# The last batch entry's store issued in two halves, over two engines' DMA queues

## The diff under test

SyncE stores only partitions 0 to 63 of the last entry. ScalarE, after its last GELU, waits for the same add as SyncE and stores partitions 64 to 127 through its own DMA queue, signalling a new semaphore. SyncE waits for that one as well before the program ends. The first entry's store stays whole on SyncE.

```diff
+        stored_by_scalar = sem("stored_by_scalar")
...
                 for b in range(B):
                     sp.wait_ge(y_ready, b + 1)
-                    sp.dma_start(out[b], x[:, b, :]).then_inc(stored, 16)
+                    rows = slice(0, P if b < B - 1 else P // 2)
+                    sp.dma_start(out[b, rows], x[rows, b, :]).then_inc(stored, 16)
                 sp.wait_ge(stored, 16 * B)
+                sp.wait_ge(stored_by_scalar, 16)
...
                         last.then_inc(gelu_done, 1)
+
+
+                act.wait_ge(y_ready, B)
+                act.dma_start(out[B - 1, P // 2:P], x[P // 2:P, B - 1, :]).then_inc(stored_by_scalar, 16)
```

## The computation

```python
x = attn_L0(x, ctx) + x                       # D = 16 channels for q and k
x = x + cross_attention(layer_norm(x), ctx, wq1, ..., bias_v1)   # 16 heads of 128
x = x + cross_attention(layer_norm(x), ctx, wq2, ..., bias_v2)
h = layer_norm(x, ln_mlp_scale, ln_mlp_offset)
h = gelu(h @ w_fc1 + b_fc1) @ w_fc2 + b_fc2   # 256 -> 1024 -> 256
return x + h
```

## Baseline

| | us |
|---|---|
| median of 3 runs | 157.26 |
| range of the 3 runs | 157.23 to 157.72 |
| the profiled execution's own time | 157.56 |
| its span on the slowest core (core 4) | 155.8 |
| spans of the eight cores | 154.8 to 155.8 |
| PE busy on core 4 | 151.6 (97%) |
| DVE busy | 107.5 (69%) |
| ACT busy | 97.3 (62%) |

### One profiled run, no edit

One profiled execution on the slowest core, in us unless ns is written; L12 is line 12 of the kernel. 1 busy time (PEld: TensorE's weight loads), 2 busy tenths in 40 slices (PEclk: granted clock), 3 DMA queues, 4 the chain that ended last, 5 costly groups with the idle time before them and its releaser, 6 DMA issues.

```text
span 155.8 us, 3270 instructions; the slowest of 8 cores (154.8 to 155.8 us)
## 1 busy us (share of the span) xinstructions
PE 151.6 (97%) x1176; PEld 144.8 (93%) x1176; DVE 107.5 (69%) x203; ACT 97.3 (62%) x250; POOL 74.9 (48%) x66
## 2 busy tenths in 40 slices
PE   7999999999999999999999999999999999999993
PEld 7778999999899998989999999999989999999992
DVE  0185779575566875899984693553788797757981
ACT  3289779366696788895274074369986793615430
POOL 1233844988559371729814310478992223301700
PEclk9999999999999999999999999999999999999999
DMA  5899979889368579978996034034000004400001
GB/s 124 198 333 316 319 146 284 284 271 284 113 165 229 152 107 269 254 203 208 322 222 170 0 139 137 0 137 135 6 0 0 0 4 90 179 4 2 0 0 67
DMA packets 8023, 22.87 MB, mean 147 GB/s; under 512 B 832, under 2 KB 2368, under 8 KB 7880
## 3 DMA queue, kind: packets, MB, share of 16 engines
q1 hardware_dynamic: 7464, 22.15, 50.3%
q10 hardware_dynamic: 544, 0.52, 1.3%
HBM read 22.15 MB, written 0.52 MB: 146 GB/s over the span
## 4 chain that ended last, share of the span: by engine, by line
PE 90%; DMA 5%; POOL 1%; ACT 1%; SPq 1%; issue 0%; DVE 0%
PE bank L438 28%; PE bank L591 14%; PE bank L426 14%; PE bank L557 9%; PE bank L581 9%; DMA raw<-w_all 5%; PE bank L618 5%; PE bank L568 4%; PE bank L626 4%; PE bank L532 1%; PE bank L539 1%; POOL wk_lo L301 1%; ACT wk_hi L655 0%; ACT qT L690 0%; PE bank L524 0%
## 5 line engine op out<-in xcount | busy, mean ns | idle before, releaser
L709 ACT ACTIVATE prob<-bank,nmax 128x129 f32<-128x129 f32 x64 | 22.7, 376 | 10.0 <-DVE nmax L837 8.5
L405 POOL TENSOR_TENSOR prob<-prob,rinv 128x512 f32<-128x512 f32 x16 | 17.8, 1118 | 22.8 <-DVE rinv L844 22.8
L301 POOL TENSOR_TENSOR wq_lo<-raw,wq_hi 128x1024 fp32r<-128x1024 f32 x6 | 14.3, 2385 | 11.5 <-ACT wq_hi L655 11.5
L301 POOL TENSOR_TENSOR wk_lo<-raw,wk_hi 128x1024 fp32r<-128x1024 f32 (+1 forms) x5 | 11.1, 2218 | 13.4 <-ACT wk_hi L655 13.4
L557 PE MATMUL bank<-kT,qT 128*128 128x129 f32 x128 | 16.9, 275 | 0.0
L581 PE MATMUL bank<-pT,v 128*128 128x128 f32 x128 | 16.9, 275 | 0.0
L301 POOL TENSOR_TENSOR wv_lo<-raw,wv_hi 128x1024 fp32r<-128x1024 f32 x6 | 14.3, 2386 | 4.4 <-ACT wv_hi L655 4.4
L837 DVE TENSOR_REDUCE nmax<-bank 128x2 f32<-128x258 f32 x32 | 12.8, 420 | 5.0 <-PE bank L557 4.7
L829 DVE SCALAR_TENSOR_TENSOR qT<-bank,bq_scaled 128x512 f32<-128x512 f32 x16 | 11.0, 686 | 7.5 <-PE bank L438 7.5
L581 PEld LDWEIGHTS bank<-pT,v 128*128 128x128 f32 x128 | 15.8, 191 | 0.2
L557 PEld LDWEIGHTS bank<-kT,qT 128*128 128x128 f32 x128 | 15.8, 191 | 0.2
(11 more groups left out here) (103 smaller groups left out, 382.4 us busy)
## 6 DMA issues: line engine op xcount, KB each, us to landing
raw<-w_all SPq DMA_DIRECT2D x33, 512.0 KB, 7.3
bv_less_bias_v<-bv_less_bias_v_rows SPq DMA_DIRECT2D x8, 256.0 KB, 7.0
v<-fc_in SPq DMA_DIRECT2D x1, 1024.0 KB, 5.0
raw<-w_all SPq DMA_DIRECT2D x2, 256.0 KB, 8.0
bo_rows<-bo_all SPq DMA_DIRECT2D x1, 384.0 KB, 6.9
cin<-ctx_in ACTq DMA_DIRECT2D x1, 256.0 KB, 3.6
x<-x_in ACTq DMA_DIRECT2D x1, 256.0 KB, 5.5
bv_less_bias_v_rows<-v SPq DMA_DIRECT2D x1, 256.0 KB
```

The lines of the kernel that those rows point to most:

```text
L301: eng.tensor_tensor(w_lo, src, w_hi.bitcast(f32), ALU.subtract).then_inc(lo_count((kind, n))[0], 1)
L405: pool.tensor_tensor(prob[:, u % 2, :, 0:P], prob[:, u % 2, :, 0:P], rinv[:, u % 2, :].unsqueeze(2).to_broadcast([P, HG, P]), ALU.mult).th ...
L709: last = act.activation(prob[:, u % 2, h, :], score_ps[half][:, j * TS:(j + 1) * TS], ACT.Exp, bias=nmax[:, u % 2, half, j:j + 1], accum_o ...
```

## Measured

New time over old: 1.0045, so close to no change.

With the change the kernel takes 158.12 us (median of 18 runs), against 157.35 us for the kernel before over its 18 runs. The ratio is 1.0045, with a 95% interval of 1.0028 to 1.0062: slower by 0.71 us (0.0045 x 157.35), and by at least 0.44 us. The ratio leaves out the executions that a lower granted clock of TensorE had lengthened, one of the change's 18 (160.21 us). The median of before was 157.26 us over its first three runs.

A forecast was written before the change was run, and what follows sets the result against it. The prediction took TensorE to bound the kernel until the last add. From 157.26 us it subtracted 0.07 us for the shorter issue, with data time and waits unchanged, giving about 157.2 us, range 156.9 to 157.6 us.

The forecast's parts named there:

- What bounds, and where the change acts: Whole kernel: TensorE bounds until the last add; the change reaches only the tail behind it, about 2.3 us.
- A half of 64 rows would take 0.27 us: Issue of the last store: 0.27 us for each half against 0.34 us for 128 rows, saving 0.07 us.
- I expect those 0.45 us or so to stay: Last store's data movement: same 128 KB on the same 16 DMA engines, so about 0.45 us unchanged, whichever queue feeds them.
- The wait before the first byte ... paid by each half alike, side by side: Last store: waits before the first byte and from last byte to landing run in parallel for both halves; no size given.
- The strongest way to slower, ScalarE's queue landing after 3.6 us: Last store: ScalarE's queue, long unused, lands after 3.6 us, not 1.8 us, giving about 159.1 us; slower overall had 0.08.

## Looking back

### Why the prediction was wrong

The prediction was 157.2 us (156.9 to 157.6), no change, with a chance of 0.08 for slower; the kernel took 158.12 us, slower by 0.45% (0.28% to 0.62%) than the kernel before beside it (157.35 us).

**The main cause.** A store of 64 partitions is a dearer operation than one of 128. Alone, with no second store and without ScalarE, it took 0.53 us to issue where 128 partitions took 0.34 us, its first byte moved 1.15 us after the issue's start in place of 0.80 us, and from the end of the last add to the end of the span it took 2.43 us against 2.24 us for the whole entry, although it moved half the bytes (means of the eight cores; the other times are of one core). The same 64 KB as half the columns of all 128 partitions took 1.98 us. Halving the entry by columns over the same two engines (128 partitions, 512 bytes each) brought the issues back from 0.53 and 0.56 us to 0.34 and 0.38 us, the stretch behind the last add from the change's 2.78 us to 2.28 us, and the ratio to the kernel before from 1.0045 to 0.9989 (0.9954 to 1.0024). So of the 0.54 us by which the stretch had grown, 0.50 us go with the partitions, and 0.04 us are left for having two stores and ScalarE's queue. Most of it lies ahead of the first byte, which came 0.35 us later.

**What bounds, and where the change acts: right.** The prediction said that the change reaches only what lies behind the last add, about 2.3 us. The add itself was not moved: it began between 152.16 and 152.72 us on the eight cores after, 152.17 and 153.18 us before, and PE was busy for 151.4 and 151.6 us.

**"A half of 64 rows would take 0.27 us" to issue: the step that failed first.** It was worked out from one store of 128 rows (0.34 us) and one load of 256 (0.49 us), as if issue time were a line in the number of rows. It measured 0.53 us on SyncE and 0.56 us on ScalarE, so the term was not a gain of 0.07 us but a loss of 0.19 us (SyncE) and 0.22 us (ScalarE). Both points of the line had all 128 partitions; nothing in it spoke of fewer.

**"I expect those 0.45 us or so to stay": wrong.** This was the time in which the last store's bytes move, taken as fixed by the bytes and the 16 DMA engines. In slices of 0.05 us it was 0.55 us before, not 0.45 us, and 0.75 us after. The bytes and the engines were the same, as the prediction said; but an engine needed 53 ns for a packet in place of 43 ns (8.5 us of engine time for 160 packets against 6.2 us for 144). Part of the 0.20 us comes with the halves by columns as well: on the eight cores the transfer took 0.55 to 0.60 us before, 0.60 to 0.70 us with the halves by columns and 0.75 us with the halves by partitions. Nor does half the data move in half the time: 64 KB alone took 0.40 us by columns and 0.45 us by partitions on the same core.

The Trainium skill bears on this. In "SBUF — State Buffer", section "Door 1: The DMA port swizzle", it says that DMA bandwidth depends on how many of SBUF's 16 ports the partitions reach, and by its formula partitions 0 to 63 reach 8 of them. The trace agrees in direction, with 53 ns for a packet in place of 43 ns; that ports are the reason is the page's account, and no run here shows a port. The port rule speaks of the rate, so it leaves the larger part, the first byte's 0.35 us, as it is.

**"The wait before the first byte ... paid by each half alike, side by side": half right.** The two waits do run side by side; but each had grown, from 0.80 to 1.15 us. The issue itself grew by 0.19 us of these 0.35 us; from its end to the first byte it was 0.46 us before and 0.62 us after, and what lengthened that wait no run shows. The wait behind the last byte stayed: 0.88 us before, 0.83 us after.

**The strongest way to slower, ScalarE's queue landing after 3.6 us: did not happen.** In the change ScalarE's half landed 2.3 us after its issue. The whole entry stored through ScalarE's queue alone landed in 1.7 to 1.9 us, took 0.37 us to issue and lengthened the stretch by 0.09 us. The 3.6 us belonged to a load of 256 KB among other loads. The side on which the time came out had 0.08, and the named mechanism was not the one.

In "DMA: Bandwidth & Descriptors", section "Rules for kernel authors", the Trainium skill says of two transfers to disjoint partition halves "Don't bother" and advises one transfer of 128 partitions, because both halves go over the same 16 engines. The trace agrees that there is nothing to gain, and the measurement is worse than that rule's reason alone would make it: two halves by columns share the engines just as much and cost 0.04 us, two by partitions 0.54 us.

**Where my first theory behind the result fell.** I had thought that two engines issuing at the same moment lengthen each other's issue. Both halves through SyncE in sequence (0.53 and 0.60 us), ScalarE's half begun 0.44 us later (0.53 and 0.54 us) and one half alone (0.53 us) each refuted that; at most 0.03 us of ScalarE's 0.56 us can be the meeting of two issues. What two halves at once do add is in the transfer: ScalarE's half landed 2.3 us after its issue beside SyncE's and 2.0 us when begun later. From one half alone to both at once the stretch grew by 0.35 us (2.43 to 2.78 us), but by columns it grew by 0.30 us too (1.98 to 2.28 us), so this is mostly the price of the second 64 KB in either shape.

**What stays open.** Whether the issue's length goes by the count of partitions or by some other trait of the 64-partition form was not tried; neither 32 nor 96 partitions were run, and in `out` a half by partitions is one block of 64 KB where a half by columns is 128 pieces of 512 bytes. The single halves were profiled in one execution each. Of the measured 0.71 us the stretch explains 0.54 us; the other 0.17 us lie within the uncertainty of the ratio. In the profiled execution 2.2 us lay outside the longest span against 1.8 us before, but 13 of the 17 executions of the change on which the ratio rests had 1.75 to 1.84 us there, so this is no part of the change.

### What to carry to other kernels

A store at the very end of a kernel costs mostly fixed waits, here 0.80 us before the first byte and 0.88 us behind the last, against 0.55 us of data; splitting it leaves the waits in each part. If such a store has to be split, keep all 128 partitions in each part and cut the free dimension. That only avoids the loss: even so the split here gained nothing (ratio 0.9989, 0.9954 to 1.0024), and rows shorter than 512 bytes were not tried. Before assuming that half a transfer costs half, find in the trace one with the same number of partitions as the half.

### What the runs showed of the hardware

- Issue time was no line in the number of rows: 128 partitions of 1 KB took 0.34 us, 128 of 512 bytes 0.34 us, 64 of 1 KB 0.53 us, on SyncE; ScalarE took 0.37 to 0.38 us for 128 partitions and 0.53 to 0.56 us for 64.
- Issued back to back on one queue, the second store of 64 partitions took 0.58 to 0.60 us to issue, the first 0.53 us; the second was also that of partitions 64 to 127, and the two were not told apart.
- Two stores of 128 partitions, issued within 0.01 us of each other on two engines, did not lengthen each other's issue by more than 0.01 us (0.34 us together and alone on SyncE, 0.38 and 0.37 us on ScalarE), and together moved their 128 KB in 0.60 to 0.70 us against 0.55 to 0.60 us for the one store.
- The second 64 KB beside the first added 0.30 us to the stretch behind the last add by columns and 0.35 us by partitions, while 64 partitions in place of 128 for the same bytes added 0.45 us (one store) and 0.50 us (two).
